# Slot transposes moved from TensorE to transposing DMA transfers, in a linear-attention and FFN kernel

### What does this kernel compute?

```python
# attention half: x is [8, 2048, 1024], 16 heads of 64
xn = layernorm(layernorm(x)) * ln_g + ln_b
w  = sigmoid(xn @ Wx @ Ww + bw); k = xn @ Wk; v = xn @ Wv; r = sigmoid(xn @ Wr)
# for each step t and each head:
state = (1 - w_t)[:, None] * state + k_t[:, None] * v_t[None, :]
out_t = r_t @ state
x = x + layernorm(out @ Wo)
# FFN half, int8-like weights with a scale for each group of 128 rows:
h = layernorm(layernorm(x)) * gamma + beta
y = silu(h @ dequant(q1, s1) + b1)
x1 = layernorm(x)
x = x + layernorm(x1 + 0.5 * (y @ dequant(q2, s2) + b2))
```

### Which lines change?

The three transposes of a slot become transfers that SyncE issues with `dma_start_transpose`: the input and k from SBUF to SBUF, and x2 when the FFN loads it back from DRAM, 512 tokens at a time. The prologue's four chunks are still transposed by TensorE. Gamma and beta are applied to the transposed input where it landed. The last sub-block of the scaled k gets a tile of its own (`kt3`). The TensorE groups, the two plain VectorE copies out of `tb` and their semaphores go away. The layer-norm columns, the FFN bias and the identity come in one transfer issued first on SyncE, where they were three transfers from ScalarE and three from SyncE.

```diff
+        e.dma_start(out=colt[:, :], in_=cols).then_inc(d_c0, 16)
         x_load(0)
         x_load(1)
...
-        for dst, src in ((cU, c_U), (msk, c_MSK), (g2col, g2c), (b2col, b2c), (b1col, b1c)):
+        for dst, src in ((cU, c_U), (msk, c_MSK)):
...
         for s in range(NCH):
             if s + 6 < NCH:
                 x_load(s + 6)
+            for c in XT[s]:
+                xn_transpose(e, c)
             if s == 0:
+                k_transpose(e, 0)
                 e.wait_ge(s_cp, 26)
                 e.wait_ge(s_co, 6)
...
+            if 0 < s < NCH - 1:
+                k_transpose(e, s)
             for t in DQ[s][:1]:
                 dq_store(e, t)
...
+    def xn_transpose(e, c):
+        p, t0 = c // 2, 128 * (c % 2)
+        e.wait_ge(s_xn, c + 1)
+        if p >= 3:
+            e.wait_ge(s_mm["V"], 4 * (p - 2))
+        e.dma_start_transpose(out=xn_fm[p % 3][:, :, t0:t0 + 128],
+                              in_=xn_tm[:, :]).then_inc(d_xt, 16)
+
+    def k_transpose(e, c):
+        e.wait_ge(s_kt, 8 * (c + 1))
+        if c:
+            e.wait_ge(s_sa, c)
+        e.dma_start_transpose(out=khtm[:, :].rearrange("q (k f) -> q k f", k=KSL),
+                              in_=kt3[:, :, :].rearrange("q k t -> q (k t)")).then_inc(d_kh, 16)
...
     def fx_load(e, g):
-        for j in range(4):
-            c = 4 * g + j
-            e.dma_start(out=fxn2[g % 2][:, :].rearrange("q (s t) -> q s t", s=KSL)
-                        [:, :, 128 * j:128 * (j + 1)],
-                        in_=xn2_d[L * c:L * (c + 1), :].rearrange(
-                            "q (s t) -> q s t", s=KSL)).then_inc(d_fx[g % 2][j], 16)
+        e.dma_start_transpose(out=fxn2[g % 2][:, :].rearrange("q (k t) -> q k t", k=KSL),
+                              in_=xn2_d[512 * g:512 * (g + 1), :]).then_inc(d_fx[g % 2], 16)
...
-    def tensor_kT(e, c):
...
     def tensor_sadd(e, c):
-        e.wait_ge(s_kh, c + 1)
+        e.wait_ge(d_kh, 16 * (c + 1))
+        if c:
+            e.wait_ge(s_S, c)
...
-    def tensor_x2T(e, c):
...
-        for c in XT[s]:
-            tensor_xT(e, c)
         fill(3)
         tensor_P(e, s, 0)
         fill(4)
         tensor_PV(e, s, 0)
         tensor_P(e, s, 1)
-        if s:
-            tensor_x2T(e, s - 1)
         fill(5)
         tensor_PV(e, s, 1)
-        if s + 1 < NCH:
-            tensor_kT(e, s)
         fill(6)
...
     def vector_xnf(e, c):
...
-        e.wait_ge(s_tx, c + 1)
+        if c < 4:
+            e.wait_ge(s_tx, c + 1)
+        else:
+            e.wait_ge(d_xt, 16 * (c - 3))
...
+            xf = xn_fm[p % 3][:, k, t0:t0 + 128]
+            ins = e.tensor_scalar(out=xf,
+                                  in0=tx_bank(c)[:, 128 * k:128 * (k + 1)] if c < 4 else xf, scalar1=gcol[:, k:k + 1],
...
     def vector_kt(e, c, hh):
...
             if hh == 0:
-                e.wait_ge(s_tk, c)
+                e.wait_ge(d_kh, 16 * c)
...
-    def vector_x2f(e, c):
-        e.wait_ge(s_tx2, c + 1)
-        if c >= 2:
-            e.wait_ge(d_n[c % 2], 16 * (c // 2))
-        e.tensor_copy(out=xn2f[c % 2][:, :], in_=tbb[:, :]).then_inc(s_x2f, 1)
...
-        if s:
-            vector_x2f(e, s - 1)
         vector_pe(e, s, 1)
...
-            e.tensor_copy(out=khtm[:, :], in_=tbb[:, :]).then_inc(s_kh, 1)
```

More of the change, by code:

```diff
@@ L50, in build_constants @@
     msk = (np.arange(L)[:, None] <= np.arange(L)[None, :]).astype(np.float32)
-    return dict(c_U=U.astype(np.float16), c_MSK=msk.astype(ml_dtypes.bfloat16),
-                c_ID=np.eye(128, dtype=np.float32).astype(ml_dtypes.bfloat16))
+    return dict(c_U=U.astype(np.float16), c_MSK=msk.astype(ml_dtypes.bfloat16))
 PRE = [("K", i) for i in range(8)] + [("Z", i) for i in range(2)] + [("R", i) for i in range(4)]
@@ L101, in build @@
     x = din("x", [T, D])
-    gc, bc = din("gc", [128, KSL]), din("bc", [128, KSL])
-    g2c, b2c, b1c = din("g2c", [128, KSL]), din("b2c", [128, KSL]), din("b1c", [128, 32])
+    cols = din("cols", [128, 128])
     bw = din("bw", [D])
@@ L109, in build @@
     c_U = din("c_U", [L, NE], F16)
-    c_MSK, c_ID = din("c_MSK", [L, 128], BF16), din("c_ID", [128, 128], BF16)
+    c_MSK = din("c_MSK", [L, 128], BF16)
     out = nc.dram_tensor("out", [T, D], F32, kind="ExternalOutput").ap()
@@ L132, in sb @@
         return nc.alloc_sbuf_tensor_at(name, shape, dt, offset=o)
-    gcol, bcol = sb("gcol", [128, KSL], F32), sb("bcol", [128, KSL], F32)
-    g2col, b2col = sb("g2col", [128, KSL], F32), sb("b2col", [128, KSL], F32)
-    b1col = sb("b1col", [128, 32], F32)
+    colt = sb("colt", [128, 128], F32)
+    gcol, bcol, g2col, b2col = (colt[:, KSL * i:KSL * (i + 1)] for i in range(4))
+    b1col = colt[:, 32:64]
+    idn = colt[:, 64:128].bitcast(BF16)
     m3c = sb("m3c", [128, 4 * NCH], F32)
@@ L150, in build @@
     msk = sb("msk", [128, 128], BF16)
-    idn = sb("idn", [128, 128], BF16)
     bwrow = sb("bwrow", [128, D + 128], BF16)
@@ L162, in build @@
         Eb.append(sb(f"Eb{i}", [128, KSL, EST], BF16))
-    ktil = sb("ktil", [128, KSL, 320], BF16)
+    ktil = sb("ktil", [128, KSL, 192], BF16)
+    kt3 = sb("kt3", [128, KSL, 128], BF16)
     rtil = sb("rtil", [128, KSL, 128], BF16)
@@ L194, in build @@
     xr = [sb(f"xr{i}", [128, D], F32) for i in range(3)]
-    xn2b = sb("xn2b", [128, D], BF16)
-    xn2f = [sb(f"xn2f{i}", [128, D], BF16) for i in range(2)]
+    xn2b = [sb(f"xn2b{i}", [128, D], BF16) for i in range(2)]
     NRA, NRB = 6, 6
@@ L264, in build @@
     s_P, s_pe, s_PV, s_y = sem("s_P"), sem("s_pe"), sem("s_PV"), sem("s_y")
-    s_tk, s_kh, s_sa, s_Sa, s_Sd, s_S = (sem("s_tk"), sem("s_kh"), sem("s_sa"), sem("s_Sa"),
-                                         sem("s_Sd"), sem("s_S"))
+    s_sa, s_Sa, s_Sd, s_S = sem("s_sa"), sem("s_Sa"), sem("s_Sd"), sem("s_S")
+    d_xt, d_kh = sem("d_xt"), sem("d_kh")
     d_xr = [sem(f"d_xr{i}") for i in range(3)]
@@ L272, in build @@
                                                sem("s_b3"), sem("s_v3"), sem("s_p3"))
-    s_x2, s_tx2, s_x2f = sem("s_x2"), sem("s_tx2"), sem("s_x2f")
+    s_x2 = sem("s_x2")
     d_dqi = [sem(f"d_dqi{i}") for i in range(3)]
@@ L283, in build @@
     d_b2 = sem("d_b2")
-    d_fx = [[sem(f"d_fx{i}{j}") for j in range(4)] for i in range(2)]
+    d_fx = [sem(f"d_fx{i}") for i in range(2)]
     d_mi = [sem(f"d_mi{j}") for j in range(3)]
@@ L404, in attn_stores @@
         e.dma_start(out=u_d[L * c:L * (c + 1), :], in_=xr[c % 3][:, :]).then_inc(d_u[c % 3], 16)
-        e.wait_ge(s_x2f, c + 1)
+        e.wait_ge(s_x2, c + 1)
         e.dma_start(out=xn2_d[L * c:L * (c + 1), :],
-                    in_=xn2f[c % 2][:, :]).then_inc(d_n[c % 2], 16)
+                    in_=xn2b[c % 2][:, :]).then_inc(d_n[c % 2], 16)
     def dq_load(e, t):
@@ L454, in sync_ffn @@
         e.wait_ge(s_r, 32)
-        e.wait_ge(s_tx, 16)
+        e.wait_ge(d_xt, 16 * (NCH - 4))
         e.wait_ge(s_kt, 8 * NCH)
@@ L473, in sync_ffn @@
             e.wait_ge(d_n[b], 16 * 8)
-        e.wait_ge(s_tx2, NCH)
         for c in range(3):
@@ L500, in tensor_prog @@
     def tensor_prog(e):
-        e.wait_ge(d_c0, 48)
+        e.wait_ge(d_c0, 16)
         tensor_xT(e, 0)
@@ L556, in tensor_xT @@
         if c >= 2:
-            e.wait_ge(s_xnf, c - 1 if c < 4 else c)
-        if c >= 5:
-            e.wait_ge(s_S, c - 4)
+            e.wait_ge(s_xnf, c - 1)
         for k in range(KSL):
@@ L616, in tensor_E @@
     def tensor_E(e, c, sl):
+        if c == 0 and sl == 0:
+            e.wait_ge(d_const, 32)
         if sl < 2:
@@ L638, in tensor_P @@
                     ins = e.matmul(up[0:sr, 512 * u + 128 * q + 32 * i:512 * u + 128 * q + 32 * i + 32],
+                                   kt3[64 * u:64 * u + 64, sl, :] if i == 3 else
                                    ktil[64 * u:64 * u + 64, sl, KT_OFF[i]:KT_OFF[i] + sr],
@@ L667, in tensor_PV, with tensor_sadd @@
         ins.then_inc(s_PV, 1)
-    def tensor_kT(e, c):
+    def tensor_sadd(e, c):
+        e.wait_ge(d_kh, 16 * (c + 1))
         if c:
[L672 to L679, removed]
-        e.wait_ge(s_kh, c + 1)
+            e.wait_ge(s_S, c)
         for h in range(NH):
@@ L757, in tensor_ffn @@
                     e.wait_ge(s_y, 2 * NCH)
-                if N == NF + 10:
-                    tensor_x2T(e, NCH - 1)
                 if N >= NF + 3:
@@ L815, in vector_prog @@
             vector_dequant2(e, m)
-        vector_x2f(e, NCH - 1)
         for m in range(4, 32 - NQ2E):
@@ L838, in vector_xnf @@
         t0 = 128 * (c % 2)
-        e.wait_ge(s_tx, c + 1)
+        if c < 4:
+            e.wait_ge(s_tx, c + 1)
+        else:
+            e.wait_ge(d_xt, 16 * (c - 3))
         if c == 0:
-            e.wait_ge(d_c0, 48)
-        if p >= 3:
-            e.wait_ge(s_mm["V"], 4 * (p - 2))
+            e.wait_ge(d_c0, 16)
         for k in range(KSL):
-            ins = e.tensor_scalar(out=xn_fm[p % 3][:, k, t0:t0 + 128],
```

(35 more changed lines are left out.)

### Where does the old version spend its time?

One profiled execution on the slowest core, in us unless ns is written; L12 is line 12 of the kernel. 1 busy time (PEld: TensorE's weight loads), 2 busy tenths in 40 slices (PEclk: granted clock), 3 DMA queues, 4 the chain that ended last, 5 costly groups with the idle time before them and its releaser, 6 DMA issues.

```text
span 938.8 us, 18369 instructions; the slowest of 8 cores (934.0 to 938.8 us)
## 1 busy us (share of the span) xinstructions
PE 881.6 (94%) x6204; PEld 470.5 (50%) x6280; DVE 441.4 (47%) x866; ACT 375.4 (40%) x604; POOL 261.9 (28%) x303
## 2 busy tenths in 40 slices
PE   2898879999999999999889999999999999999995
PEld 1645446666666666666444444444444444444442
DVE  4211688888888888777774253200331004300123
ACT  2327544665746565747443401233013321043111
POOL 3435133333333333222220034310242003420041
PEclk9799889999999999999799999999999999999999
DMA  8999754455554545458969962130123101210011
GB/s 247 310 291 299 212 172 147 166 172 172 160 159 165 181 158 158 158 180 261 295 221 309 320 200 90 45 90 1 45 76 85 20 1 46 90 45 0 1 68 45
DMA packets 57559, 137.61 MB, mean 147 GB/s; under 512 B 21978, under 2 KB 22106, under 8 KB 56316
## 3 DMA queue, kind: packets, MB, share of 16 engines
q1 hardware_dynamic: 56972, 136.25, 46.2%
q0 software_dynamic: 64, 0.13, 0.1%
q10 hardware_dynamic: 432, 0.04, 0.0%
HBM read 102.98 MB, written 33.69 MB: 146 GB/s over the span
## 4 chain that ended last, share of the span: by engine, by line
PE 77%; DVE 10%; issue 6%; DMA 3%; ACT 3%; DVEq 0%; POOL 0%; SPq 0%; ACTq 0%; POOLq 0%
PE pb L778 23%; PE up L744 15%; PE op L744 8%; PE pb L611 7%; PE pb L596 7%; PE pb L582 6%; DVE xn_fm L845 3%; DMA wsa<-Wk 3%; PE up L623 2%; PE pb L528 1%; DVE ktil L875 1%; DVE bn L925 1%; DVE xr L920 1%; PE up L638 1%; PE tb L696 1%
## 5 line engine op out<-in xcount | busy, mean ns | idle before, releaser
L778 PE MATMUL pb<-fw,fh 128*128 128x512 bf16 x1004 | 220.6, 379 | 1.1
L778 PEld LDWEIGHTS pb<-fw,fh 128*128 128x128 bf16 x1024 | 100.2, 98 | 120.8
L744 PE MATMUL up<-fxn,fw 128*128 128x512 bf16 x647 | 149.3, 379 | 0.9
L1037 DVE SCALAR_TENSOR_TENSOR ft<-pb,ft 128x512 f32<-128x512 f32 x32 | 22.1, 691 | 236.3 <-PE pb L778 232.1
L744 PEld LDWEIGHTS up<-fxn,fw 128*128 128x128 bf16 x664 | 64.9, 98 | 78.1
L1193 ACT ACTIVATE fh<-up,b1col 128x512 bf16<-128x512 f32 x83 | 57.1, 688 | 102.2 <-PE up L744 102.2
L1209 ACT ACTIVATE fo<-ft,rs 128x1024 f32<-128x1024 f32 (+1 forms) x17 | 20.1, 1188 | 181.6 <-POOL rs L1320 181.6
L1135 ACT ACTIVATE Eb<-up 128x454 bf16<-128x454 f32 x128 | 62.9, 546 | 40.5 <-PE up L623 40.5
L744 PE MATMUL op<-fxn,fw 128*128 128x512 bf16 x325 | 77.2, 379 | 0.2
L1310 POOL TENSOR_SCALAR rs<-mv 128x1 f32<-128x1 f32 x16 | 3.8, 237 | 239.5 <-DVE mv L1047 239.4
L596 PE MATMUL pb<-wM,xn_fm 128*128 128x512 bf16 x241 | 59.2, 386 | 2.0 <-ACT wM L1072 1.2
(11 more groups left out here) (112 smaller groups left out, 1184.2 us busy)
## 6 DMA issues: line engine op xcount, KB each, us to landing
dqi<-q SPq DMA_DIRECT2D x58, 512.0 KB, 5.3
w_d<-dqw SPq DMA_DIRECT2D x48, 256.0 KB, 2.8
xr<-x SPq DMA_DIRECT2D x16, 512.0 KB, 5.4
u_d<-xr SPq DMA_DIRECT2D x16, 512.0 KB, 6.0
fw<-w_d SPq DMA_DIRECT2D x4, 2048.0 KB, 12.6
fu<-u_d SPq DMA_DIRECT2D x16, 512.0 KB, 4.4
out<-fo SPq DMA_DIRECT2D x15, 512.0 KB, 2.9
xb<-x SPq DMA_DIRECT2D x14, 512.0 KB, 3.5
```

Source lines behind the costliest of these rows:

```text
L744: ins = e.matmul(bank, fw1[:, c0:c0 + 128], fx[:, 512 * k:512 * (k + 1)], start=(k == 0), stop=(k == KSL - 1), skip_group_check=True)
L778: ins = e.matmul(pb[i % 4], fh[:, 512 * k + 128 * j:512 * k + 128 * (j + 1)], fw2[:, D * k + 512 * hf:D * k + 512 * (hf + 1)], start=(k == ...
L1037: e.scalar_tensor_tensor(out=tl, in0=pb[i % 4], scalar=0.5, op0=ALU.mult, in1=tl, op1=ALU.add).then_inc(s_t, 1)
```

### How long did it take before?

| | |
|---|---|
| time, median of 3 runs | 939.44 us (939.15 to 939.6) |
| profiled execution | 940.37 us, span 938.8 us on its slowest core |
| TensorE busy | 881.6 us (94%) |
| VectorE busy | 441.4 us (47%) |
| ScalarE busy | 375.4 us (40%) |
| GpSimd busy | 261.9 us (28%) |
| DMA queue of SyncE | 136.25 MB, 46.2% of 16 engines |
| chain that ended last | PE 77%, DVE 10%, issue 6%, DMA 3%, ACT 3% |

### What was expected?

Slots were taken as bound jointly by TensorE (24.25 of 24.88 us busy) and a mixed chain of waits through VectorE, GpSimd and ScalarE; 939.4 - 21 + 4 = 922 us, between 908 and 955 us 8 times in 10.

### What happened to the run time?

Run time went down by 0.56%.

The changed kernel takes 933.75 us (median of 4, 933.39 to 934.53); the kernel before took 939.3 us beside it. The ratio is 0.9944, 95% interval 0.9926 to 0.9961: faster by about 5 us, where 17 us were forecast. The profiled execution's slowest core is core 0 with a span of 932.6 us.

The account below looks back on a forecast made before the run.

Parts of the forecast that it names:

- 21 us gained by 15 slots at 1.4 us each: Each of 15 slots loses three groups of eight transposes and two VectorE copies; 1.4 us per slot, 21 us in all.
- 4 us lost in slot 14: In slot 14, k's transfer goes out behind a 2 MB weight load and the first 1 MB transposed load; 4 us charged.
- the landing times of the new transfers hide everywhere but in slot 14: k has some 10 us between its last product and the state update, so transfers of 2.8 to 6.2 us cost nothing.
- 1.2 us on the mixed chain: Slot's waits through VectorE, GpSimd, ScalarE back to TensorE: x2's copy 0.68 us, then a k transpose group 0.55 us, removed.
- 1.7 on TensorE: Three transpose groups leave each slot's matmul stream: 0.61 and 0.55 us, the input's of the same shape; about 1.7 us.
- Landing times of 3 to 6 us: On the shared queue, 256 KB transposing transfers land like known ones: stores in 2.8 us, FFN loads in 6.2 us.
- The rival of the forecast: 256 KB transfers hold the queue 12 us or more; state update waits 2 us per slot, FFN load 15 late; 965 us; slower 0.33.

### Why was the prediction wrong: a slot's gain was near, slot 0's cost was missed?

The forecast was 922 us from 939.4: 21 us gained by 15 slots at 1.4 us each, 4 us lost in slot 14. Measured were 933.75 us, a ratio of 0.9944 (0.9926 to 0.9961).

**The main cause.** The slots did get shorter, but about 10 us came back in slot 0. There the first transposing transfer was issued on SyncE behind the 1 MB load of the weight scales; it landed 20.9 us after its issue, VectorE waited 14.0 us for it with the masked product behind, and TensorE stood idle. With only the two scale loads moved behind the two transposing transfers of slot 0, that wait was 2.5 us, slot 0 took 27.9 us instead of 38.5 (means of eight cores), and the kernel 926.5 us, a ratio of 0.9862 (0.9838 to 0.9885). With slot 0's two transposes done by TensorE and all others by transfers, the ratio was 0.9837 (0.9812 to 0.9862), about 924 us, close to the forecast. So slot 0 explains some 7 to 10 of the 12 us by which the forecast missed.

**The step that failed: where a transfer does not hide.** The forecast assumed that the landing times of the new transfers hide everywhere but in slot 14, and charged 4 us there and nothing in slot 0. It took slot 14 from the DMA engines' busy share of 0.99 between 440 and 465 us. But the same share stood at about 1 up to 104 us in the kernel before, with the prologue's weights in the queue and slot 0's transposes due right behind. Before the change those transposes needed nothing from SyncE's queue: TensorE transposed what was already on the chip. The change tied them to a queue that was full, and slot 0 took 10.0 us more.

**Near, in part by luck: what a slot gains.** The estimate was 1.2 us on the mixed chain, 1.7 on TensorE, so 1.4 us. Slots 1 to 12 took 302.6 us before and 287.1 after (means of eight cores): 1.29 us a slot. The mechanism was the forecast one: the groups of eight transposes left TensorE's stream, and the copy of x2 no longer stands before the masked product. But the mean mixes unlike slots. Slots 1 and 2 gained 2.5 us each; in slot 1 TensorE stood idle for 4.8 of 24.7 us before, so the chain through VectorE counted most there. Slots 3 to 12 gained 1.04 us on average. Those whose gaps are filled with blocks of the K projection now take 23.5 to 23.8 us, with TensorE busy all or nearly all of the time. Those that fill with blocks of the R projection take 24.5 to 24.9 us, since TensorE then waits 1.0 to 1.4 us for ScalarE's copy of the output; this is a new limit that the estimate left out. And TensorE's own work in a slot with all three groups fell by 1.3 us (24.75 to 23.47 us busy), not by 1.7; the input's group stood in only 12 slots.

**Right on landing, not on engine time: what a transfer costs where the queue is not full.** Landing times of 3 to 6 us were assumed; the k transfer landed in 3.2 us and the input's in 4.8 us (medians), beside 3.9 us for a plain store of 256 KB. The Trainium skill, Advanced Engine Details and Errata, section X-Bar Transpose (TRN2), says that transposing DMAs are as fast as regular ones. By these medians the trace roughly agrees; by the time that the DMA engines were busy it does not. In slots 3 to 12 their busy share rose from 0.52 to 0.68 while the rate of bytes rose only from 163 to 191 GB/s (means of eight cores). Worked out from these, with the other transfers taken as unchanged, one of the 19 added transfers kept all 16 engines busy for about 1.8 us; 256 KB of the traffic before took 0.8 us. This is an estimate. The rival of the forecast, a transfer that holds the queue for 12 us or more in every slot and so gives 965 us, did not happen; its mechanism did, once, in slot 0 (14.12 us).

**Wrong in part: slots 13 to 15.** If the 15 slots of the forecast are slots 1 to 15, it counted 4.2 us of gain here and charged 4 us. They took 63.8 us up to the first FFN block, 61.8 before: 2 us worse instead of even. The wait that was charged, of the state update for k's transfer in slot 14, did come, but took 1.7 us. More was lost in another place: TensorE waited 7.6 us at the first FFN block (3.0 before; both on the slowest core). The traces of these cores show SyncE held for 16.25 us at the issue of the first transposed FFN load (13.46 us for the four plain loads before), stores of dequantised weights behind it, and VectorE waiting up to 6.5 us for one (2.4 before). With that load moved one slot earlier SyncE was held only 6.80 us there, but the stretch still took 62.8 us and the ratio was 0.9917 (0.9896 to 0.9937), overlapping that of the change. The DMA engines were nearly full in all three kernels (busy share 0.92 before, 0.98 after, 0.99 with the load moved) and moved the same 279 to 280 GB/s (means of eight cores). That their load sets the length of these slots, whatever the order, fits this but was only argued; what they would take with fewer bytes was not measured.

**No part of the gain from the columns.** The packing of the columns alone gave a ratio of 1.0001 (0.9989 to 1.0013). The FFN itself took 1.5 us less (460.4 for 461.9 us); no term of the forecast has that, and no run isolates it.

**Why the scales hold the queue so long** is open. In the kernel before, the engines moved 121 to 132 GB/s at a busy share of 0.41 to 0.54 from 104 to 112 us, against 300 GB/s shortly before; in the changed kernel, 99 to 107 GB/s from 108 to 116 us. The trace gives no landing time for the scale loads; that they are what is in flight then is read from the order of the queue alone. The load of 1 MB reads 8 rows and repeats each 16 times. The Trainium skill, DMA: Bandwidth & Descriptors, section Rules for kernel authors, says that an outermost dimension below 16 confines a transfer to at most that many engines; a share near one half agrees with 8 of 16, but no run here reshaped the load.

### What carries over to other kernels?

When a step moves from an engine to a transfer, look for the place where its queue is fullest and the consumer earliest; here it was the first use behind the prologue's loads. A median landing time from a steady stage says nothing of it. Put loads that nobody needs yet behind the first transfer that somebody waits for: here that order alone was worth 7 to 8 us, beside the 5 us that the whole change had gained without it. And where profiled executions have different slowest cores, compare stretches over all cores before a difference of a few microseconds is given a cause.

### What did the runs show of the hardware that was not expected?

- A transposing transfer of 256 KB counts as 1056 packets under 512 bytes: with two of them fewer (slot 0's, done by TensorE), the packets fell from 85219 to 83107. Its issue holds SyncE for about 1.24 us, against 0.32 us for a plain store of the same size.
- Issue is not free of the queue: behind a full one the same instruction held SyncE for 14.12 us, and with it every later transfer of that program.
- After TensorE's idle stretch of 14.8 us in slot 0 its granted clock was at the lower of its two levels (0.50 in the windows, 1.2 of 2.4 GHz) until past 120 us; the output projection of slot 1 then took 5.27 us, and 3.62 us in later slots at full clock.
